# A stack of 3x3 convolutions laid out as two half images, one mirrored, with every product as four concurrent 64x64 products

## The edit

The partitions now hold channels of the upper half image and of the lower half image, the lower one with its rows in mirrored order, so that the two meet at the last row. A step takes 8 rows of region A (from the outer edge inwards) and 8 of region B (from the seam outwards) of both halves; with the crossed pairing of partitions and outputs of region B, each of the four 64x64 quadrants of TensorE has a product of its own. A 3x3 tap is one such group of four. The ring holds 5 steps, each step has 4 banks (two steps in flight, four before), the copies `terms_beside` and the small `..._beside` maps are gone, and rows at the seam and at the crossing of the regions are copied one at a time. The weights of the V terms are made on GpSimd for all four layers. The first normalisation is done in pieces of 16 rows, the same four that the steps take. The own rows are picked by products with 0/1 matrices. Cores of the lower half of an image work on mirrored weights and write mirrored rows. The deformable part is otherwise as it was.

```diff
-CHUNKS_OF = PAIRS // CHUNK
+ROWS = H0 // 2
+CHUNKS_OF = ROWS // (2 * CHUNK)
-TERM_RING = 4
-BESIDE_RING = 3
+TERM_RING = 5
+EDGE_STEPS = [n for n in range(STEPS_OF) if n % CHUNKS_OF == 0 or n % (2 * CHUNKS_OF) == 2 * CHUNKS_OF - 1]
...
+        def odd_banks(n):
+            return psum[:, 4 * (n % 2):4 * (n % 2) + 2, :]
+
+        def even_banks(n):
+            return psum[:, 4 * (n % 2) + 2:4 * (n % 2) + 4, :]
+
+        def both_rows(banks, width):
+            return banks.rearrange("p b (r w) -> p b r w", w=width)
+
+        def chunk_rows(t, p, col, step, n):
+
+            a, b, pitch = CHUNK * p, ROWS - CHUNK * (p + 1), W0 + 2
+            return view(t[:, a, col:col + 1], ((b - a) * pitch, 2), (pitch, CHUNK), (step, n))
+
...
+        def ring_at(n, region):
+
+            slot = n % TERM_RING
+            return CHUNK * (TERM_RING - 1 - slot if region else slot)
+
+        def ring_terms(n, v):
+            a, b = ring_at(n, REGION_A), RING_ROWS + ring_at(n, REGION_B)
+            return view(terms[:, v, a, 0:1], ((b - a) * PAIR_W, 2), (PAIR_W, CHUNK), (1, PAIR_W))
+
+        def term_rows(n, region, dy):
+
+            i, p = divmod(n, CHUNKS_OF)
+            first, swapped = ROWS - CHUNK * (p + 1) if region else CHUNK * p, i % 2 == 1
+            runs = []
+            for k in range(CHUNK):
+                r = first + dy + k
+                there = REGION_B if r >= ROWS // 2 else REGION_A
+                if r < 0:
+                    continue
+                if r == ROWS:
+                    runs.append([seam[:, i % 2], None, k, 1])
+                elif swapped and there != region:
+                    runs.append([cross[region], None, k, 1])
+                else:
+                    at = ring_at(CHUNKS_OF * i + (ROWS - 1 - r if there else r) // CHUNK, there) + r % CHUNK + RING_ROWS * there
+                    if runs and runs[-1][1] is not None and runs[-1][1] + runs[-1][3] == at:
+                        runs[-1][3] += 1
+                    else:
+                        runs.append([None, at, k, 1])
+            return runs
+
...
-            def main_products(n, v, to, start):
-
-                i, first = n // CHUNKS_OF, n % TERM_RING * CHUNK
+            def term_products(n, v, to, d, start):
+
+                i, p = divmod(n, CHUNKS_OF)
+                for region in range(2):
+                    dy = -d if region else d
+                    for g, top in enumerate((True, False)):
+                        swapped = region == REGION_B
+                        row = 1 - g if swapped and i % 2 else g
+                        col = 1 - g if swapped and not i % 2 else g
+                        ky = 1 + dy if top else 1 - dy
+                        part, out_part = (HI if row else LO), (HI if col else LO)
+                        for edge, at, k, n_rows in term_rows(n, region, dy):
+                            of = edge[part, v, :] if edge is not None else terms[part, v, at:at + n_rows, :]
+                            mm = pe.matmul(to[out_part, region, PAIR_W * k:PAIR_W * (k + n_rows)], u4[part, i, v, ky, :], of,
+                                           start=start, stop=not start, skip_group_check=True)
+                return mm
+
+            def products(n, v, to, start):
+
+                i, p = divmod(n, CHUNKS_OF)
                 if n % CHUNKS_OF == 0:
                     pe.wait_ge(u_made, i + 1)
                 pe.wait_ge(main_made[v], n + 1)
                 settled(pe)
-                pe.matmul(by_rows(to, PAIR_W), u4[:, i, v, MAIN, :], terms[:, v, first:first + CHUNK, :], start=start, stop=False,
-                          skip_group_check=True)
-
-            def beside_products(n, v, to):
-
-                pe.wait_ge(above_made, n + 1)
-                pe.wait_ge(below_made, n + 1)
-                settled(pe)
-                return pe.matmul(to, u4[:, n // CHUNKS_OF, v, BESIDE, :], terms_beside[:, n % BESIDE_RING, v, :], start=False, stop=True,
-                                 skip_group_check=True)
-
-            def inner_main(n):
-                for v, to, taken in ((V2, odd_bank(n), odd_taken), (V3, even_bank(n), even_taken)):
-                    if n >= V_BANKS:
-                        pe.wait_ge(taken, n - V_BANKS + 1)
+                term_products(n, v, to, 0, start)
+                if n in EDGE_STEPS:
+                    pe.wait_ge(edges_inner if v in (V2, V3) else edges_outer, EDGE_STEPS.index(n) + 1)
+                    settled(pe)
+                mm = term_products(n, v, to, -1, False)
+                if p < CHUNKS_OF - 1:
+                    pe.wait_ge(main_made[v], n + 2)
+                    settled(pe)
+                return term_products(n, v, to, 1, False)
+
+            def inner(n):
+                for v, to, taken, made in ((V2, odd_banks(n), odd_taken, m2_made), (V3, even_banks(n), even_taken, m3_made)):
+                    if n >= 2:
+                        pe.wait_ge(taken, n - 1)
                         settled(pe)
+                    products(n, v, to, True).then_inc(made, 1)
 
             def outer(n):
-                for v, to, seed, made in ((V4, odd_bank(n), minus_made, odd_made), (V1, even_bank(n), plus_made, even_made)):
+                for v, to, seed, made in ((V4, odd_banks(n), minus_made, odd_made), (V1, even_banks(n), plus_made, even_made)):
                     pe.wait_ge(seed, n + 1)
                     settled(pe)
+                    products(n, v, to, False).then_inc(made, 1)
 
...
+            def halving(layer, src, level, ready):
+
+                own = w3s[:, CONVS.index(layer)]
+                for pair in range(level.pairs):
+                    at = PE_AT[layer] + 2 * pair
+                    bank_free(at)
+                    bank_free(at + 1)
+                    for ky in (1, 2, 0):
+                        ready(pair, ky)
+                        for kx in range(K):
+                            for region in range(2):
+                                first = level.rows - CHUNK * (pair + 1) if region else CHUNK * pair
+                                for g, part in enumerate((LO, HI)):
+                                    r0 = 2 * first + (2 - ky if g else ky - 1)
+                                    skip = 1 if r0 < 0 else 0
+                                    rows = src[part, r0 + 2 * skip:r0 + 2 * CHUNK - 1:2, kx:kx + 2 * level.side - 1:2]
+                                    to = tile_of(at + region, level)[(LO, HI)[g ^ region], skip:]
+                                    mm = pe.matmul(to, own[part, ky, kx, :], rows, start=ky == 1 and kx == 0,
+                                                   stop=ky == 0 and kx == K - 1, skip_group_check=True)
                     mm.then_inc(pe_tiles, 2)
 
-            def plain(layer, src, src_beside, level, prev, shortcut=None, halo=0):
-                for t in range(level.tiles):
-                    at = PE_AT[layer] + t
-                    emptied(prev, t + 1)
...
+            def plain(layer, src, gap, level, prev, shortcuts=0):
+
+                own = w3s[:, CONVS.index(layer)]
+                for pair in range(level.pairs):
+                    at = PE_AT[layer] + 2 * pair
+                    if shortcuts:
+                        pe.wait_ge(shortcut_made, shortcuts - level.pairs + pair + 1)
+                    else:
+                        bank_free(at)
+                        bank_free(at + 1)
+                    for d in (0, -1, 1):
+                        if d == 0:
+                            emptied(prev, 2 * pair + 2)
+                        elif d == -1 and pair == 0:
+                            pe.wait_ge(seams, SEAM_AT[prev])
+                            settled(pe)
+                        elif d == 1 and pair < level.pairs - 1:
+                            emptied(prev, 2 * pair + 4)
+                        elif d == 1 and gap:
+                            pe.wait_ge(crossings, CROSS_AT[prev])
+                            settled(pe)
+                        for kx in range(K):
+                            for region in range(2):
+                                first = level.rows - CHUNK * (pair + 1) + gap if region else CHUNK * pair
+                                dy = -d if region else d
+                                for g in range(2):
+                                    row = g ^ 1 if region and gap else g
+                                    col = g ^ 1 if region and not gap else g
+                                    ky = 1 - dy if g else 1 + dy
+                                    skip = 1 if first + dy < 0 else 0
+                                    rows = src[(LO, HI)[row], first + dy + skip:first + dy + CHUNK, kx:kx + level.side]
+                                    mm = pe.matmul(tile_of(at + region, level)[(LO, HI)[col], skip:], own[(LO, HI)[row], ky, kx, :],
+                                                   rows, start=d == 0 and kx == 0 and not shortcuts, stop=d == 1 and kx == K - 1,
```

(199 more changed lines are left out.)

689 lines of the change are left out of this document (293 added, 396 removed).

## The computation

```python
def basic_block(x, w1, w2, stride=1, ds=None):
    out = relu(conv3(x, w1, stride) * BN_S)          # 3x3, 64 channels in and out
    out = conv3(out, w2, 1) * BN_S
    identity = conv1x1(x, ds, stride) * BN_S if ds is not None else x
    return relu(out + identity)
# x: (2, 64, 128, 128) float32
y = group_norm(x)
y = basic_block(y, e0b0c1, e0b0c2); y = basic_block(y, e0b1c1, e0b1c2); f0 = y      # 128x128
y = basic_block(y, e1b0c1, e1b0c2, 2, e1b0ds); y = basic_block(y, e1b1c1, e1b1c2); f1 = y   # 64x64
y = basic_block(y, e2b0c1, e2b0c2, 2, e2b0ds); y = basic_block(y, e2b1c1, e2b1c2)   # 32x32
y = (relu(deconv2(y, dec0w) * BN_S) + f1) * BN_S
y = (relu(deconv2(y, dec1w) * BN_S) + f0) * BN_S
x = x + y
x = x + deform_conv(group_norm(x), offsets=conv3(group_norm(x), w_off) + b_off, w_def)
```

## Where the time went without the edit

| what | value |
|---|---|
| measured time, median of 3 | 590.33 us (590.19 to 590.93) |
| span of the profiled execution, slowest of 8 cores | 588.4 us (585.2 to 588.4) |
| PE busy | 527.5 us, 90% of the span |
| DVE, ACT busy | 336.1 us, 262.0 us |
| PE busy between 36 and 260 us | 219.2 of 224.0 us |
| DVE busy there | 173.3 us |
| PE busy between 260 and 375 us | 111.6 of 115.0 us |
| granted TensorE clock in both stretches | 1.00 |

### Profiler output for the unedited kernel

One profiled execution on the slowest core, in us unless ns is written; L12 is line 12 of the kernel. 1 busy time (PEld: TensorE's weight loads), 2 busy tenths in 40 slices (PEclk: granted clock), 3 DMA queues, 4 the chain that ended last, 5 costly groups with the idle time before them and its releaser, 6 DMA issues.

```text
span 588.4 us, 5884 instructions; the slowest of 8 cores (585.2 to 588.4 us)
## 1 busy us (share of the span) xinstructions
PE 527.5 (90%) x1874; PEld 291.3 (50%) x1874; DVE 336.1 (57%) x580; ACT 262.0 (45%) x341; POOL 25.9 (4%) x33
## 2 busy tenths in 40 slices
PE   0799999999999999999999997984997679989996
PEld 0654444444444444343344444831644568878884
DVE  2697887888867777740006620059537784666310
ACT  1255556445465444442322301357339766675210
POOL 4000000000000000017000000000002100000000
PEclk9999999999999999999999999998796887989898
DMA  8500550000000000172000000000310000000001
GB/s 232 169 1 1 165 169 2 0 1 0 1 0 2 0 2 0 54 232 86 0 0 1 1 0 1 0 2 0 74 30 15 16 2 1 0 17 1 18 21 22
DMA packets 12887, 19.69 MB, mean 33 GB/s; under 512 B 9274, under 2 KB 10394, under 8 KB 11576
## 3 DMA queue, kind: packets, MB, share of 16 engines
q1 hardware_dynamic: 12568, 17.71, 10.3%
q10 hardware_dynamic: 288, 1.57, 1.0%
HBM read 16.71 MB, written 1.49 MB: 31 GB/s over the span
## 4 chain that ended last, share of the span: by engine, by line
PE 82%; DVE 5%; ACT 4%; DMA 4%; issue 3%; POOL 1%; SPq 0%; DVEq 0%; ACTq 0%
PE psum L720 19%; PE psum L712 18%; PE psum L825 7%; PE psum L813 7%; PE psum L1043 6%; PE psum L997 6%; PE psum L766 5%; PE psum L882 3%; PE psum L853 3%; DMA x_raw<-x 3%; PE psum L955 2%; PE psum L836 2%; PE psum L820 2%; ACT dist L1312 1%; PE psum L1019 1%
## 5 line engine op out<-in xcount | busy, mean ns | idle before, releaser
L720 PE MATMUL psum<-terms_beside,u 128*128 128x512 f32 x256 | 126.5, 596 | 4.8 <-issue 4.6
L712 PE MATMUL psum<-terms,u 128*128 128x512 f32 x256 | 125.7, 593 | 0.9 <-DVE terms L1484 0.5
L720 PEld LDWEIGHTS psum<-terms_beside,u 128*128 128x128 f32 x256 | 47.4, 190 | 70.4 <-issue 70.3
L712 PEld LDWEIGHTS psum<-terms,u 128*128 128x128 f32 x256 | 48.3, 190 | 62.1 <-issue 60.8
L1158 ACT ACTIVATE terms_beside<-terms 64x2048 f32<-64x2048 f32 x24 | 45.8, 1910 | 60.4 <-DVE terms L1484 60.4
L997 PE MATMUL psum<-hat,win 128*128 128x144 f32 x256 | 48.6, 329 | 3.8 <-DVE val L511 2.0
L997 PEld LDWEIGHTS psum<-hat,win 128*128 128x128 f32 x256 | 42.8, 209 | 10.5 <-issue 9.2
L1312 ACT ACTIVATE dist<-psum 128x1024 f32<-128x1024 f32 x36 | 36.8, 1032 | 21.8 <-PE psum L955 21.6
L882 PE MATMUL psum<-zeros 128*128 128x256 f32 x100 | 30.0, 461 | 16.9 <-DMA x_raw<-x 16.9
L1682 DVE TENSOR_SCALAR dist<-dist 128x1024 f32<-128x1024 f32 x36 | 26.5, 735 | 26.9 <-ACT dist L1312 26.8
L1484 DVE TENSOR_TENSOR terms<-xm 128x512 f32<-128x512 f32 x64 | 39.9, 691 | 1.5 <-ACT xm L1146 1.5
(11 more groups left out here) (178 smaller groups left out, 657.9 us busy)
## 6 DMA issues: line engine op xcount, KB each, us to landing
raw<-x SPq DMA_DIRECT2D x4, 1024.0 KB, 12.2
x_raw<-x SPq DMA_DIRECT2D x3, 1024.0 KB, 12.2
w3s<-w SPq DMA_DIRECT2D x1, 2304.0 KB, 14.8
later_w4s<-w ACTq DMA_DIRECT2D x1, 1152.0 KB, 7.4
w3hs<-w3h SPq DMA_DIRECT2D x1, 1152.0 KB, 7.7
x_raw<-x SPq DMA_DIRECT2D x2, 512.0 KB, 16.7
out<-outt SPq DMA_DIRECT2D x6, 128.0 KB, 2.8
woffs<-woff SPq DMA_DIRECT2D x1, 576.0 KB, 16.2
```

Source lines behind the costliest of these rows:

```text
L712: pe.matmul(by_rows(to, PAIR_W), u4[:, i, v, MAIN, :], terms[:, v, first:first + CHUNK, :], start=start, stop=False, skip_group_check=True)
L720: return pe.matmul(to, u4[:, n // CHUNKS_OF, v, BESIDE, :], terms_beside[:, n % BESIDE_RING, v, :], start=False, stop=True, skip_group_che ...
```

## Forecast, written ahead of the run

The prediction took TensorE to bound the kernel where the change acts, with DVE close to a second bound. It summed 590 - 40 - 3 - 18 - 8 = 521 us, put at 525 for waits of the coarser pipeline, range 507 to 550.

## Measured

Change in run time: -14.8%.

The kernel after takes 502.98 us (median of 4 runs, 502.21 to 503.82) against 590.33 us: a ratio of 0.8522, 95% interval 0.8508 to 0.8536, or 87.4 us less.

What follows compares the result with a forecast made beforehand.

Steps and rivals of the forecast that it cites:

- the cost of a round: e0 layers: a round of four 64x64 products costs 0.86 to 0.95 us; 192 rounds, 165 to 182 us.
- split runs: e0 layers: runs that a ring's end or the seam splits add some 6 us; likely 185 us in all.
- a gap of 7 us: Before the halving layer: shrinks by about 3 us, as the first pair of tiles needs only early rows.
- TensorE bounds the e0 layers: Where the change acts: TensorE busy nearly all of the time from 36 to 375 us, products back to back.
- DVE as a second bound: Steps that also add rows: DVE 10.6 us beside TensorE's 10.3 to 11.4; close to binding, 4 us allowed within the range.
- The allowance for waits of the coarser pipeline: Whole kernel: the sum of 521 us put at 525 us for waits of the coarser pipeline.
- The smaller layers: Layers after e0: nine rounds for twelve per 32 rows, shortcut halved, some waits; 118 us become about 100, 18 less.
- The step on the own rows: dec1: masked picking leaves DVE, two calls of 2.88 us and smaller ones; about 8 us less.
- The way to a slower kernel that the prediction named: Four-wide rounds do not overlap, 1.3 us each: e0 250 us, about 610 us in all; slower given 0.05.

## Review

### Why the prediction was right in direction and too high

**The main cause of the measured 87.4 us** is that a 3x3 layer needs three rounds of products where it needed four, each round four 64x64 products at once in the four quadrants of TensorE. Put a fourth round of zero-weight products back into every 3x3 layer, and the kernel takes 583.3 us: 80.3 of the 87.4 us are the rounds. Send all four products of a round through only two of the quadrants, in the four full-size layers (e0) alone, and it takes 666.3 us, and a round there 1.72 us in place of 0.87: at 512 columns the concurrency is real and complete. The prediction had this mechanism; what failed were sizes of its sum, the cost of a round first.

**The cost of a round was priced too high.** The prediction took 0.86 to 0.95 us a round, and likely 185 us for the e0 layers with 6 us for split runs. They took 167.2 us, 192 rounds at 0.87. The 0.95 came from the old halving layer (3x3 with stride 2), 22.8 us over 24 rounds. But that is the price of a halving layer, and not of quadrant products. In the kernel after, the products of its halving layer start from 200.9 to 217.8 us, 18 rounds at 0.94 us, while 54 plain rounds at 64x64 take 45.6 us in its chain, about 0.85 each. Its products of the same shape, the plain ones (`ht`) and those of the halving layer (`xm`):

```profile
L872 PE MATMUL psum<-ht,w3s 64*64 64x512 f32 x264 | 32.1, 589 | 0.0
L822 PE MATMUL psum<-xm,w3s 64*64 64x512 f32 x138 | 17.6, 619 | 0.0
```

One instruction takes 619 ns there, against 589 in the plain layers. The old halving layer has 623. These layers read every second row and every second column of their input; that this is why is likely and was not tried. The e0 layers read their rows whole, and the 0.86 us that three full-width products of the kernel before gave was the price to use.

**The split runs were charged 6 us and cost next to nothing.** These are the products that are cut in two where a ring ends or the seam lies. A round of 10 instructions needs 0.57 us at 57 ns each, behind 0.85 us of columns. Only when all products of the e0 layers were cut to at most 256 columns, 18 instructions a round, did the instructions show: a round took 1.02 us and the kernel 529.3 us. At 32x32, where a round is 256 columns, they are already what bounds (0.46 us for eight instructions).

**The e0 layers of the kernel before were read 7 us too short.** The prediction took them to end at 256.1 us, with a gap of 7 us that would shrink by 3. The list had left the short pieces out; the products ran on to 263.0 us. The base was 231.8 us and not 225, and there was no gap to close. So where the prediction summed 43 us of gain up to the halving layer, the trace has 61.2: 64.6 in the layers, less 3.4 for the longer start, a term that the prediction did not have. The new layout needs the row at the seam in its first steps, and TensorE is idle for 4.2 us until ACT has copied it.

**"TensorE bounds the e0 layers" was nearly right, and the copies were not free.** The kernel before, freed from its fourth step on of its copies of neighbouring rows and of nothing else, took 584.1 us, 7.5 less than the kernel before measured beside it. The copies held TensorE up for about 8 us, in twelve waits, nine of them of about half a microsecond, and in slower pieces behind them, in a stretch where it showed 98% busy. Each time the copy on ACT (1.91 us) ended 0.1 us before TensorE went on, and that on DVE (1.22 us) had ended before it. The prediction gave them nothing. Nor did it see that 5.2 us of products on zeros stood in the old e0 stretch. The 64.6 us gained in the e0 layers are, as an estimate from these numbers, 55 for 64 rounds, 8 for the copies and 5 for the products on zeros, less 3 to 4 by which the new layers, at 0.87, stay above the 0.85 us of a plain round. The 7.1 us by which the kernel after with a fourth round (583.3) stays under the kernel before (590.3) are not the copies alone: that run has 10.8 us less in e0 and 5.3 less at 64x64, where its 1x1 shortcut is shorter, and 9.2 us more in the other stretches.

**DVE as a second bound did not come.** The prediction had 10.6 us of DVE for a step that also adds rows (its three terms add up to 11.1) beside 10.3 to 11.4 of TensorE. In the e0 stretch DVE is busy 125 of 167 us, 7.8 us in the mean of its 16 steps, and TensorE has one unbroken piece of 166.5 us in the chain. The allowance for waits of the coarser pipeline, 4 us on top of the sum, was not used.

**The smaller layers gained 30.4 us and not 18**: 93.8 to 67.6 us at 64x64, 27.0 to 22.8 at 32x32. The 24 rounds that fall away at 64x64 alone are 20.6 us at the prediction's own 0.86, and the 1x1 shortcut there fell from 7.3 us (four pieces of 1.83) to about 3. At 32x32 the waits between layers, about 0.8 us each, ate part of it, as forecast; the floor of 57 ns an instruction and a drop of the clock, 1.5 us, did too, and were not forecast. There too the base was misread: 118 us in the prediction, 120.8 by the chain.

**The step on the own rows failed in sign.** 8 us less were forecast for taking the masked picking of each core's own 32 rows off DVE; the stretch from the first deconvolution to the second group norm became 4.3 us longer. Two things were missed. The work went to TensorE, where it stood on the path: with the zeroing and the picking products taken out, the kernel took 498.0 us and the stretch 28.7 in place of 34.0 us. And 8 us were not to be had in the new kernel even without that work: with the picking products gone too the stretch is just 1.2 us under the 29.9 of the kernel before, with ACT's evictions and squares in its chain. The chain of the kernel before has 6.8 us of picking on DVE in that stretch (two calls of 2.88 us and a piece of 1.05); what its removal alone would have brought there was not tried.

**The way to a slower kernel that the prediction named**, rounds of 1.3 us because issue or weight loads keep four products from overlapping, did not happen: 0.87 us at 512 columns, and 1.02 with every product cut to at most 256.

### What to carry to other kernels

When half of a weight matrix is zeros, count products in rounds of quadrants and look for a layout that gives each quadrant work of its own; price a round from products that read their input as the new ones will, as here from the plain layers (0.86 us) and not from a layer of stride 2 (0.95 us). Keep such products at 512 columns: at 57 ns an instruction and eight to ten instructions a round there is room within 0.85 us; at 256 columns eight of them (0.46 us) already exceed the half of that. A TensorE that is 98% busy can still be held up: look in the chain for short waits that recur. Before moving work to a freer engine, ask which engine will bound that very stretch after the change; and before reading a gap out of a list of the longest pieces, ask for that window in full.

### What was not expected of the hardware

TensorE's granted clock dropped in the first 32x32 layer of the kernel after. Busy times and granted clock (after POOL's) around it:

```profile
266.90:269.30 2.40, 0.01 (x2) 0.01 (x1) 2.15 (x4) 0.00 (x0) 0.00 (x0) 1.00 0.00 0
269.30:270.00 0.70, 0.67 (x12) 0.63 (x16) 0.00 (x0) 0.00 (x0) 0.00 (x0) 1.00 0.00 0
270.00:272.00 2.00, 2.00 (x31) 1.85 (x26) 0.00 (x0) 0.00 (x0) 0.00 (x0) 0.65 0.00 0
272.00:274.00 2.00, 2.00 (x25) 1.83 (x22) 0.00 (x0) 0.00 (x0) 0.00 (x0) 0.50 0.00 0
274.00:276.00 2.00, 2.00 (x31) 1.41 (x24) 0.00 (x0) 0.54 (x1) 0.00 (x0) 1.00 0.00 0
```

The engine had been idle for 2.4 us while DVE added and clamped the last 64x64 layer. The clock stood at 0.50, the lower level of 1.2 GHz, between 272 and 274 us, though the engine was busy again by then. That layer took 6.0 us. Core 1 of the same execution, also idle for 2.4 us there, kept its clock, and the layer took 4.5 us:

```profile
269.80:272.00 2.20, 2.16 (x36) 1.74 (x40) 0.00 (x0) 0.00 (x0) 0.00 (x0) 1.00 0.00 0
272.00:274.36 2.36, 2.36 (x44) 2.16 (x38) 0.00 (x0) 0.00 (x0) 0.00 (x0) 1.00 0.00 0
```

So the drop cost 1.5 us. It came on seven of the eight cores. In the kernel before, idle for 1.6 us at the same place, no core had it within that layer. The idle time alone does not decide it, as core 1 shows, and what does stays open.
